# Gate and up of a gated MLP by Strassen-Winograd products: three silu products move from GpSimd to VectorE, and the weight sums are waited for at the products that use them

## Chip, cores and metric

The kernel runs on all 8 cores of one Trainium2 chip. Each core takes one batch element of 4096 tokens of width 1024 through the whole layer; the cores don't talk to each other. The metric is device microseconds of the slowest core.

## The reference, cut to what matters

The layer is an RWKV block (time mix and channel mix) with a residual and a layer norm, followed by a gated MLP whose weights are integers times 1/127. Only the MLP is touched here:

```python
gate = jnp.einsum('bsd,hd->bsh', x, wg)      # HIDDEN = 3072, DIM = 1024
up   = jnp.einsum('bsd,hd->bsh', x, wu)
h    = jax.nn.silu(gate) * up
y    = jnp.einsum('bsh,dh->bsd', h, wd)
x    = _layernorm(x + y)
```

## The kernel before

The kernel is written by hand, engine by engine: each engine runs one instruction list in the order of the code, and engines meet at semaphores (`wait_ge`, `then_inc`). The phases before the MLP (to about 1630 us) are not touched by the change.

The MLP works in four stages (`NG`) of 1024 tokens. A stage has a gate and up part and then a down part. The gate and up part has 24 blocks (`NW`), n even for 256 columns of gate and n odd for the same 256 columns of up, so that a pair of blocks gives two tiles of h, `hb[2u]` and `hb[2u+1]`. A block is a 2x2 block matrix product done with seven half-size products in place of eight (Strassen's scheme in Winograd's form). Each product is four matmuls of 128x512 (`g_product`, L1487 for all of them). Their operands are:

- seven planes of the activations in `yp`, made once for a stage;
- seven weight tiles in `ws[n % 4]`: tiles 0 to 3 are loaded (`g_load`, a DMA issued by GpSimd, L1350), and `g_combine` on VectorE makes the rest. Its first sum (L1361) writes tiles 4 and 5, its second (L1362) tile 6, and its third (L1364) overwrites tiles 0 and 3 in place. Each adds 1 to `G_wc`, so the sums of block n are done at 3n + 3.

The products are named by number: p6 reads tile 2, p2 tile 1, p1 tile 6, p7 tile 3, p3 tile 4, p5 tile 5, p4 tile 0. TensorE's order interleaves two blocks: p6(n), p3(n-1), p2(n), p5(n-1), p1(n), p4(n-1), p7(n). In the first block of a stage only p6, p2, p1, p7 stand (16 matmuls), and at the end of the part p3, p5 and p4 of the last block remain, with the first twelve matmuls of the down part put between p5 and p4.

Results leave PSUM in two steps. ScalarE copies partial results to `cp[n % 2][0..2]` (`g_q6_copy` L1593, `g_p2_copy` L1601, `g_u2_copy` L1609); p1, p5 and p3 wait for these. VectorE then finishes three quarters of the block in place: `g_c12` (L1654, after p3), `g_c22` (L1660, after p5) and `g_c21` (L1666, after p7). p4 waits for g_c12, p2 of the block after the next for g_c22, and the next p7 for g_c21. For a gate block ScalarE takes silu of the four quarters (`g_silu`, L1620) into `sg`. For an up block the silu is multiplied in: `g_h` on VectorE makes one quarter from PSUM (L1675), and `g_h_pool` on GpSimd the other three (L1475, L1478, L1481), each float32 times bfloat16 into bfloat16, 128x512. GpSimd issues the next load behind them, and in the first stage loads of the down weights too (L1354).

A PSUM bank of the four that p6 takes in turn is free when the silu (even n) or the g_h (odd n) of block n - 4 is done (`a_free`).

On VectorE a stage's first iteration has `g_apply` (L1680), the last step of the layer norm of the stage before, ahead of `g_combine` and `g_c21`. It waits for GpSimd's L1283.

Of the kernel before, what the change touches and what calls it, by code (L numbers as in the profile page):

```python
# [12 lines left out]
ALU = mybir.AluOpType  # L13
# [16 lines left out]
def build():  # L30
# [33 lines left out]
    def sem(name):  # L64
        return stack.enter_context(nc.semaphore(name))

    def sems(name, n):
        return [sem(f"{name}_{j}") for j in range(n)]

    def f32v(c0, *shape):  # L70
        n = int(np.prod(shape))
        ap = sb[:, c0:c0 + n]
        return ap.rearrange("p (a b) -> p a b", a=shape[0]) if len(shape) > 1 else ap

    def bf16v(c0, *shape):
        n = int(np.prod(shape)) // 2
        ap = sb[:, c0:c0 + n].bitcast(BF16)
        if len(shape) == 2:
            return ap.rearrange("p (a b) -> p a b", a=shape[0])
        if len(shape) == 3:  # L80
            return ap.rearrange("p (a b c) -> p a b c", a=shape[0], b=shape[1])
        return ap
# [1197 lines left out]
    def ln_rstd(e, s, own, own0):  # L1280
        e.tensor_scalar(vare[s], agg[s][:, 1:2], EPS, None, ALU.add).then_inc(own, 1)  # L1281
        e.wait_ge(own, own0 + 1)
        e.tensor_tensor(rstd[s], vare[s], mhalf[:, 0:1], ALU.pow).then_inc(own, 1)  # L1283
# [18 lines left out]
    cp = [[f32v(Y0 + 14336 + 1536 * j + 512 * a, 512) for a in range(3)] for j in range(2)]  # L1302
    sg = [[bf16v(Y0 + 17408 + 1024 * j + 256 * a, 512) for a in range(4)] for j in range(2)]
# [3 lines left out]
    G_ld, G_wc, G_wd = sems("G_ld", 4), sem("G_wc"), sem("G_wd")  # L1307
# [8 lines left out]
    NW = 2 * (HC // 2)  # L1316
    NB = NG * NW


    def done(n, p):  # L1320
        i, m = n // NW, n % NW
        before = 7 * NW * i
        if p in (6, 2, 1, 7):
            k = (6, 2, 1, 7).index(p)
            return before + (k + 1 if m == 0 else 4 + 7 * (m - 1) + (1, 3, 5, 7)[k])
        k = (3, 5, 4).index(p)
        return before + 4 + 7 * m + (k + 1 if m == NW - 1 else (2, 4, 6)[k])

    def abank(n):
        return bank[n % 4]  # L1330
# [3 lines left out]
    def cbank(n):  # L1334
        return bank[5 + n % 2]
# [3 lines left out]
    def a_free(e, n):  # L1339

        if n >= 4 and n % 2 == 0:
            e.wait_ge(G_sg, 4 * ((n - 4) // 2) + 4)
        elif n >= 4:
            e.wait_ge(G_ha, (n - 4) // 2 + 1)

    def g_load(e, n):
        if n >= 4:
            e.wait_ge(G_mm, done(n - 4, 4))
        h, u = (wg_h, wu_h)[n % 2], n % NW // 2
        e.dma_start(ws[n % 4][:, 0:4, :].rearrange("p b x -> p (b x)"), h[u]  # L1350
                    ).then_inc(G_ld[n % 4], 16)

    def g_wd_load(e, j):
        e.dma_start(wd_sb[:, 3 * j:3 * j + 3, :], wd_h.rearrange("(c p) o -> p c o", p=128)[  # L1354
            :, 3 * j:3 * j + 3, :]).then_inc(G_wd, 16)


    def g_combine(e, n):
        w = ws[n % 4]
        e.wait_ge(G_ld[n % 4], 16 * (n // 4 + 1))  # L1360
        e.tensor_tensor(w[:, 4:6, :], w[:, 0:2, :], w[:, 2:4, :], ALU.add).then_inc(G_wc, 1)  # L1361
        e.tensor_tensor(w[:, 6, :], w[:, 1, :], w[:, 2, :], ALU.add).then_inc(G_wc, 1)  # L1362
        e.wait_ge(G_wc, 3 * n + 2)
        e.tensor_tensor(w[:, 0:4:3, :], w[:, 0:3:2, :], w[:, 1:4:2, :], ALU.subtract  # L1364
                        ).then_inc(G_wc, 1)
# [79 lines left out]
    def g_gpsimd(e):  # L1445
        for i in range(NG):
            for m in range(1, NW + 1):
                p = NW * i + m - 1
                if p % 2 == 1:
                    g_h_pool(e, p)  # L1450
                if p + 4 < NB:
                    g_load(e, p + 4)
                if i == 0 and m == 1:
                    e.wait_ge(P_mm, 2 * NQ)
                    e.wait_ge(P_v, 6 * NQ)
                    e.wait_ge(P_ap, NQ)
                    e.wait_ge(P_to[0], 16 * (NQ // 2))
                if i == 0 and m % 2 == 0 and m <= 16:
                    g_wd_load(e, m // 2 - 1)
            for q in range(8):  # L1460
                t = 8 * i + q
                e.wait_ge(G_v, 4 * t + 4)
                if t >= 2:
                    e.wait_ge(G_ap, t - 1)
                ln_rstd(e, t % 2, G_pl, 2 * t)

    def g_h_pool(e, n):

        j, u = n // 2, n % NW // 2
        s, c = sg[j % 2], cp[n % 2]  # L1470
        if n >= NW and n % NW == 1:
            e.wait_ge(G_dn, 16 * (n // NW))
        e.wait_ge(G_21, n + 1)
        e.wait_ge(G_sg, 4 * j + 1)
        e.tensor_tensor(hb[2 * u + 1][:, 0:512], c[0], s[0], ALU.mult).then_inc(G_hb, 1)  # L1475
        e.wait_ge(G_12, n + 1)
        e.wait_ge(G_sg, 4 * j + 2)
        e.tensor_tensor(hb[2 * u][:, 512:1024], c[1], s[1], ALU.mult).then_inc(G_hb, 1)  # L1478
        e.wait_ge(G_22, n + 1)
        e.wait_ge(G_sg, 4 * j + 3)  # L1480
        e.tensor_tensor(hb[2 * u + 1][:, 512:1024], c[2], s[2], ALU.mult).then_inc(G_hb, 1)  # L1481


    def g_product(e, n, out, wj, yj, first):
        w = ws[n % 4]
        for c in range(4):
            ins = e.matmul(out, w[:, wj, 128 * c:128 * c + 128], yp[:, yj + c, :],  # L1487
                           start=(first and c == 0), stop=(c == 3),
                           skip_group_check=True)
        ins.then_inc(G_mm, 1)  # L1490

    def g_p6(e, n):
        e.wait_ge(G_wc, 3 * n + 3)
        i, m = n // NW, n % NW
        if m == 0:
            e.wait_ge(G_z, 4 * i + 4)
        if i == 0 and m < 4:
            q = NQ - 2 + m // 2
            e.wait_ge(P_v, 6 * q + m % 2 + 2)
        a_free(e, n)  # L1500
        if i >= 1 and m < 2:
            d = 13 + m
            e.wait_ge(G_v, 4 * (8 * (i - 1) + d // 2) + d % 2 + 1)
        g_product(e, n, abank(n), 2, YZ6, True)
# [5 lines left out]

    def g_p1(e, n):
        e.wait_ge(G_q6, n + 1)
        g_product(e, n, abank(n), 6, YZ1, False)

    def g_p7(e, n):
        if n >= 1:
            e.wait_ge(G_21, n)
        if n >= NW and n % NW == 0:
            e.wait_ge(G_v, 4 * (8 * (n // NW) - 1) + 2)
        g_product(e, n, BB, 3, YB21, True)  # L1520

    def g_p3(e, n):
# [133 lines left out]
    def g_c22(e, n):  # L1656
        c = cp[n % 2][2]
        e.wait_ge(G_mm, done(n, 5))
        e.wait_ge(G_u2, n + 1)
        e.scalar_tensor_tensor(c, cbank(n), -1.0, c, ALU.mult, ALU.add).then_inc(G_22, 1)  # L1660

    def g_c21(e, n):
        c = cp[n % 2][0]
        e.wait_ge(G_mm, done(n, 7))
        e.wait_ge(G_q6, n + 1)
        e.scalar_tensor_tensor(c, BB, 1.0, c, ALU.mult, ALU.subtract).then_inc(G_21, 1)  # L1666
# [16 lines left out]
    def g_vector(e):  # L1683

        e.wait_ge(P_mm, 2 * NQ)
        e.wait_ge(P_v, 6 * NQ)
        e.wait_ge(P_ap, NQ)
        for i in range(NG):
            for m in range(NW + 1):
                n = NW * i + m  # L1690
                if m >= 1:
                    g_c12(e, n - 1)
                    g_c22(e, n - 1)
                elif i >= 1:
                    g_apply(e, 8 * i - 1)
                if m < NW and n + 1 < NB:
                    g_combine(e, n + 1)
                if m >= 1 and (n - 1) % 2 == 1:
                    g_h(e, n - 1)
                if m < NW:  # L1700
                    g_c21(e, n)
            for q in range(8):
                t, y = 8 * i + q, yr[q % 4]
                e.wait_ge(G_r[t % 4], 16 * (t // 4 + 1))
                if t >= 2:
                    e.wait_ge(G_ap, t - 1)
                for oh in range(2):
                    d, o = 2 * q + oh, slice(oh * 512, oh * 512 + 512)
                    e.wait_ge(G_dn, 16 * i + d + 1)
                    e.scalar_tensor_tensor(y[:, o], DB[d % 3], S127 * S127, y[:, o],  # L1710
                                           ALU.mult, ALU.add).then_inc(G_v, 1)
                ln_stats(e, y, t % 2, G_v, 4 * t + 2)
                if q >= 1:
                    g_apply(e, t - 1)
                if q == 5 and i < NG - 1:
                    g_planes(e, i + 1)
        g_apply(e, NT - 1)
# [80 lines left out]
```

## Time and profile before

| | |
|---|---|
| time before, median of 3 runs | 2673.04 us (2670.63 to 2787.68) |
| the profiled execution, its time | 2671.89 us |
| the profiled execution, span of the slowest core (core 0) | 2670.0 us |
| spans of the eight cores | 2648.5 to 2670.0 us |
| mean granted TensorE clock of the cores | 0.985 to 0.986 |
| gate and up parts of the four stages on core 0 | from 1630, 1890, 2148 and 2404 us |

The span is measured from a core's first to its last instruction. "PE" is TensorE, "PEld" its weight loads, "DVE" VectorE, "ACT" ScalarE, "POOL" GpSimd. A timeline row has start, duration, engine, line, operation, and in brackets the idle time of the engine before it with what ended that. The granted clock is a share of 2.4 GHz. Matmul records are drawn with modelled ends, and a few records are missing, so a block of 28 can be counted as 27.

### The profile page before, as it was taken

Reading aid. Unit: us, or ns where it says so; the run is one execution under the profiler, and the core shown is the slowest. Engines: PE = TensorE matmul, PEld = TensorE weight load, DVE = VectorE, ACT = ScalarE, POOL = GpSimd, SP = SyncE. Lnnn points to the kernel's source line nnn. Section 1 sums busy time; section 2 is a strip of 40 time slices with the busy share of each in tenths; the row PEclk is TensorE's granted clock in tenths of the full one; section 3 lists DMA queues with packets and bytes.
Section 4 is the critical chain, followed back from the end, with each engine's and each line's share of the span. In section 5 each row is a group of like instructions: output and inputs, shape, how many; then the busy total and the mean of one; then the engine's idle time right before and its main releaser. Section 6 shows DMA issues by size and latency. Waiting matters only on the chain.

```text
span 2670.0 us, 42504 instructions; the slowest of 8 cores (2648.5 to 2670.0 us)
## 1 busy us (share of the span) xinstructions
PE 2462.1 (92%) x13499; PEld 1334.1 (50%) x13696; DVE 1600.9 (60%) x2272; ACT 1043.8 (39%) x1564; POOL 488.2 (18%) x805
## 2 busy tenths in 40 slices
PE   5999995899999999999999998889889988998898
PEld 2444443676767676764444443334333433443343
DVE  5888983688787877324454445663565356536643
ACT  5665742666666676531100002442243233313420
POOL 2132311111111110100000101331233123213321
PEclk8999998899999999999999999999999999999999
DMA  9677889565655555677666874754344344434412
GB/s 198 228 225 236 269 222 205 177 205 183 202 187 193 199 191 177 163 196 218 200 205 206 227 238 127 134 99 142 98 76 87 134 95 75 84 126 88 79 32 87
DMA packets 249835, 434.84 MB, mean 163 GB/s; under 512 B 14096, under 2 KB 118544, under 8 KB 249616
## 3 DMA queue, kind: packets, MB, share of 16 engines
q1 hardware_dynamic: 171984, 245.44, 28.2%
q0 software_dynamic: 37888, 83.89, 19.5%
q10 hardware_dynamic: 39744, 102.78, 10.5%
q8 instruction: 114, 1.87, 0.3%
q14 instruction: 105, 0.86, 0.1%
HBM read 364.95 MB, written 150.99 MB: 193 GB/s over the span
## 4 chain that ended last, share of the span: by engine, by line
PE 62%; DVE 16%; issue 9%; DMA 7%; ACT 4%; SPq 1%; ACTq 1%; DVEq 1%; POOL 0%; POOLq 0%
PE psum L1242 15%; PE psum L1487 15%; PE psum L1536 12%; PE psum L487 7%; PE psum L899 7%; DMA arena<-x 3%; DVE arena L1362 2%; DVE arena L259 2%; DMA arena<-w_d 2%; DMA w_d<-arena 2%; DVE arena L265 2%; DVE arena L974 2%; ACT arena L1620 1%; DVE arena L990 1%; DVE arena L1361 1%
## 5 line engine op out<-in xcount | busy, mean ns | idle before, releaser
L1487 PE MATMUL psum<-arena 128*128 128x512 bf16 x2634 | 600.5, 382 | 88.0 <-DVE arena L1364 62.7
L899 PE MATMUL psum<-arena 128*128 128x256 bf16 x4096 | 464.3, 274 | 39.5 <-DVE arena L974 39.4
L1487 PEld LDWEIGHTS psum<-arena 128*128 128x128 bf16 x2688 | 257.8, 98 | 429.3 <-issue 138.4
L899 PEld LDWEIGHTS psum<-arena 128*128 128x128 bf16 x4096 | 400.6, 98 | 94.4 <-issue 43.9
L1242 PE MATMUL psum<-arena 128*128 128x512 bf16 x1881 | 413.6, 379 | 2.6 <-DVE arena L1259 0.5
L487 PE MATMUL psum<-arena 128*128 128x512 bf16 x1500 | 345.9, 384 | 19.7 <-ACT arena L659 10.7
L1536 PE MATMUL psum<-arena 128*128 128x512 bf16 x1502 | 334.5, 379 | 1.8
L1593 ACT ACTIVATE arena<-psum 128x512 f32<-128x512 f32 x96 | 57.3, 597 | 642.1 <-PE psum L1487 339.7
L1242 PEld LDWEIGHTS psum<-arena 128*128 128x128 bf16 x1920 | 187.5, 98 | 225.4 <-issue 1.0
L487 PEld LDWEIGHTS psum<-arena 128*128 128x128 bf16 x1536 | 151.4, 99 | 192.1 <-issue 29.4
L1536 PEld LDWEIGHTS psum<-arena 128*128 128x128 bf16 x1536 | 149.3, 98 | 175.6
L1088 ACT ACTIVATE arena<-psum 128x1024 f32<-128x1024 f32 x128 | 130.3, 1018 | 145.1 <-PE psum L899 145.1
L259 DVE TENSOR_TENSOR_SCAN arena<-arena 128x513 f32<-128x513 f32 x128 | 149.8, 1213 | 52.9 <-DMA arena<-w_d 46.1
L1710 DVE SCALAR_TENSOR_TENSOR arena<-psum,arena 128x512 f32<-128x512 f32 x64 | 44.3, 691 | 208.7 <-PE psum L1536 208.7
L1281 POOL TENSOR_SCALAR arena<-arena 128x1 f32<-128x1 f32 x66 | 24.2, 367 | 765.0 <-DVE arena L1278 764.0
L974 DVE SCALAR_TENSOR_TENSOR arena<-psum,arena 128x1024 bf16<-128x1024 f32 x80 | 97.7, 1222 | 106.4 <-ACT arena L1088 106.1
L1654 DVE SCALAR_TENSOR_TENSOR arena<-psum,arena 128x512 f32<-128x512 f32 x96 | 66.4, 692 | 125.5 <-PE psum L1487 125.5
L1253 DVE SCALAR_TENSOR_TENSOR arena<-arena 128x1024 f32<-128x1024 f32 x32 | 39.2, 1225 | 170.3 <-DMA arena<-x 170.3
L938 PE MATMUL psum<-arena 128*128 128x512 bf16 x497 | 116.3, 388 | 18.8 <-DMA arena<-y_d 7.7
L505 DVE SCALAR_TENSOR_TENSOR arena<-arena 128x512 bf16<-128x512 f32 x192 | 130.1, 748 | 0.6
L1660 DVE SCALAR_TENSOR_TENSOR arena<-psum,arena 128x512 f32<-128x512 f32 x96 | 66.4, 692 | 98.1 <-PE psum L1487 98.1
L916 PE MATMUL psum<-arena 128*128 128x512 bf16 x496 | 109.7, 379 | 0.8
(120 smaller groups left out, 2788.7 us busy)
## 6 DMA issues: line engine op xcount, KB each, us to landing
w_d<-arena SPq DMA_DIRECT2D x96, 512.0 KB, 5.4
arena<-w_d SPq DMA_DIRECT2D x64, 768.0 KB, 6.0
arena<-x SPq DMA_DIRECT2D x68, 512.0 KB, 8.1
fk_d<-arena ACTq DMA_DIRECT2D x128, 256.0 KB, 3.2
arena<-fk_d SPq DMA_DIRECT2D x32, 1024.0 KB, 8.3
arena<-wg POOLq DMA_DIRECT2D x48, 512.0 KB, 5.1
arena<-wu POOLq DMA_DIRECT2D x48, 512.0 KB, 5.1
x_tm<-arena ACTq DMA_DIRECT2D x32, 512.0 KB, 2.9
```

Source lines behind the costliest of these rows:

```text
L259: e.tensor_tensor_scan(AB[:, a, 0:513], dw[:, b:b + 1].to_broadcast([128, 513]), w[:, a, 7:520], 0.0, ALU.mult, ALU.add).then_inc(W_sc, 1)
L487: ins = e.matmul(bank[n % 6], w_sb[p][oc // 4][:, kc, oc % 4 * 128:oc % 4 * 128 + 128], mx[p][:, kc, :], start=(kc == 0), stop=(kc == DC - 1))
L505: e.scalar_tensor_tensor(mx[p][:, dc, :], dn[:, dc, :], P["tm" + p][:, dc:dc + 1], xn[:, dc, 0:512], ALU.mult, ALU.add).then_inc(done, 1)
L899: ins = e.matmul(fkb[2 * (g % 2) + j // 2][:, :, j % 2, :], fwk_sb[g][:, kc, j * 128:j * 128 + 128], mk2[i % 2][:, kc, :], start=(kc == 0) ...
L916: ins = e.matmul(bank[6 - 2 * q + oh], mr2[i % 2][:, kc, q * 128:q * 128 + 128], fwr_sb[:, kc, oh * 512:oh * 512 + 512], start=(kc == 0), ...
L938: ins = e.matmul(out_bank(i, q, oh), yc2[i % 2][:, kc, q * 128:q * 128 + 128], wo_sb[:, kc, oh * 512:oh * 512 + 512], start=(kc == 0), sto ...
L974: e.scalar_tensor_tensor(fst[n % 4], ps[:, b:b + 2, :].rearrange("p b x -> p (b x)"), 0.0, rt2[n % 2], ALU.max, ALU.mult).then_inc(C_sv, 1)
L1088: e.activation(rt2[n % 2], ps[:, b:b + 2, :].rearrange("p b x -> p (b x)"), AF.Relu).then_inc(C_re, 1)
L1242: ins = e.matmul(bank[2 * s + oh], fkq[q % 4][:, fc, :], fwv_sb[:, fc, oh * 512:oh * 512 + 512], start=(fc == 0), stop=(fc == FC - 1))
L1487: ins = e.matmul(out, w[:, wj, 128 * c:128 * c + 128], yp[:, yj + c, :], start=(first and c == 0), stop=(c == 3), skip_group_check=True)
L1536: ins = e.matmul(DB[(2 * (t % 8) + oh) % 3], hb[hc][:, 128 * (t % 8):128 * (t % 8) + 128], wd_sb[:, hc, 512 * oh:512 * oh + 512], start=(h ...
L1654: e.scalar_tensor_tensor(c, abank(n), -1.0, c, ALU.mult, ALU.add).then_inc(G_12, 1)
```

## The change

1. `g_combine` makes tile 6 first, then tiles 4 and 5, then tiles 0 and 3.
2. `g_p6` waits for the load in place of all three sums; `g_p1` waits for the first sum (3n + 1), `g_p7` for all three (3n + 3). `g_p3`, `g_p5` and `g_p4` come behind that p7.
3. GpSimd's three products go to VectorE, as `g_h_21`, `g_h_12` and `g_h_22`: the first ahead of g_c12 of an up block, the second between g_c12 and g_c22, the third behind g_c22, ahead of g_h.
4. On VectorE `g_combine` of the next block stands behind `g_c21` of this block, in place of between g_c22 and g_h.

```diff
     def g_combine(e, n):
         w = ws[n % 4]
         e.wait_ge(G_ld[n % 4], 16 * (n // 4 + 1))
+        e.tensor_tensor(w[:, 6, :], w[:, 1, :], w[:, 2, :], ALU.add).then_inc(G_wc, 1)
         e.tensor_tensor(w[:, 4:6, :], w[:, 0:2, :], w[:, 2:4, :], ALU.add).then_inc(G_wc, 1)
-        e.tensor_tensor(w[:, 6, :], w[:, 1, :], w[:, 2, :], ALU.add).then_inc(G_wc, 1)
         e.wait_ge(G_wc, 3 * n + 2)
...
-                if p % 2 == 1:
-                    g_h_pool(e, p)
                 if p + 4 < NB:
                     g_load(e, p + 4)
...
     def g_p6(e, n):
-        e.wait_ge(G_wc, 3 * n + 3)
+        e.wait_ge(G_ld[n % 4], 16 * (n // 4 + 1))
...
     def g_p1(e, n):
         e.wait_ge(G_q6, n + 1)
+        e.wait_ge(G_wc, 3 * n + 1)
...
     def g_p7(e, n):
...
+        e.wait_ge(G_wc, 3 * n + 3)
         g_product(e, n, BB, 3, YB21, True)
...
+                up = m >= 1 and (n - 1) % 2 == 1
+                if up:
+                    g_h_21(e, n - 1)
                 if m >= 1:
                     g_c12(e, n - 1)
-                    g_c22(e, n - 1)
                 elif i >= 1:
                     g_apply(e, 8 * i - 1)
-                if m < NW and n + 1 < NB:
-                    g_combine(e, n + 1)
-                if m >= 1 and (n - 1) % 2 == 1:
+                if up:
+                    g_h_12(e, n - 1)
+                if m >= 1:
+                    g_c22(e, n - 1)
+                if up:
+                    g_h_22(e, n - 1)
                     g_h(e, n - 1)
                 if m < NW:
                     g_c21(e, n)
+                if m < NW and n + 1 < NB:
+                    g_combine(e, n + 1)
```

VectorE, one pair of blocks in the first stage, before (g_c12 is L1654, g_c22 L1660, g_c21 L1666, g_h L1675, the sums L1361, L1362, L1364):

```order
L1654 SCALAR_TENSOR_TENSOR arena<-psum,arena 128x512 [waits G_mm,G_p2]
L1660 SCALAR_TENSOR_TENSOR arena<-psum,arena 128x512 [waits G_mm,G_u2]
L1361 TENSOR_TENSOR arena<-arena 128x1024 [waits G_ld_3]
L1362 TENSOR_TENSOR arena<-arena 128x512
L1364 TENSOR_TENSOR arena<-arena 128x2x512 [waits G_wc]
L1675 SCALAR_TENSOR_TENSOR arena<-psum,arena 128x512 [waits G_mm,G_sg]
L1666 SCALAR_TENSOR_TENSOR arena<-psum,arena 128x512 [waits G_mm,G_q6]
L1654 SCALAR_TENSOR_TENSOR arena<-psum,arena 128x512 [waits G_mm,G_p2]
```

And now (g_c12 is L1662, g_c22 L1668, g_c21 L1674, g_h L1683, the moved products L1473, L1480, L1487; L1361 is now the sum of tile 6 and L1362 that of tiles 4 and 5):

```order
L1361 TENSOR_TENSOR arena<-arena 128x512 [waits G_ld_2]
L1362 TENSOR_TENSOR arena<-arena 128x1024
L1364 TENSOR_TENSOR arena<-arena 128x2x512 [waits G_wc]
L1473 TENSOR_TENSOR arena<-arena 128x512 [waits G_21,G_sg]
L1662 SCALAR_TENSOR_TENSOR arena<-psum,arena 128x512 [waits G_mm,G_p2]
L1480 TENSOR_TENSOR arena<-arena 128x512 [waits G_12,G_sg]
L1668 SCALAR_TENSOR_TENSOR arena<-psum,arena 128x512 [waits G_mm,G_u2]
L1487 TENSOR_TENSOR arena<-arena 128x512 [waits G_22,G_sg]
L1683 SCALAR_TENSOR_TENSOR arena<-psum,arena 128x512 [waits G_mm,G_sg]
L1674 SCALAR_TENSOR_TENSOR arena<-psum,arena 128x512 [waits G_mm,G_q6]
L1361 TENSOR_TENSOR arena<-arena 128x512 [waits G_ld_3]
```

The sums now stand behind g_c21, which waits for the last product of a block, and three operations more stand between the sums and the next g_c21 in every second block.

TensorE, one block before, from p6 (first row) to p7 (last row; every product is one matmul with its waits and three more, which are left out where they would only repeat):

```order
L1487 MATMUL psum<-arena 128x512 [waits G_wc,G_sg]
...
L1487 MATMUL psum<-arena 128x512 [waits G_22]
...
L1487 MATMUL psum<-arena 128x512 [waits G_q6]
...
L1487 MATMUL psum<-arena 128x512 [waits G_12]
...
L1487 MATMUL psum<-arena 128x512 [waits G_21]
```

And now (products are L1493):

```order
L1493 MATMUL psum<-arena 128x512 [waits G_ld_2,G_sg]
...
L1493 MATMUL psum<-arena 128x512 [waits G_22]
...
L1493 MATMUL psum<-arena 128x512 [waits G_q6,G_wc]
...
L1493 MATMUL psum<-arena 128x512 [waits G_12]
...
L1493 MATMUL psum<-arena 128x512 [waits G_21,G_wc]
```

The order of the matmuls is the same; the wait for the sums (`G_wc`) has left the first product and stands at the fifth and the seventh.

## Rows read from the trace of the kernel before

**Rows 1.** The page, part 1: busy time, share of the span, instructions.

```profile
PE 2462.1 (92%) x13499; PEld 1334.1 (50%) x13696; DVE 1600.9 (60%) x2272; ACT 1043.8 (39%) x1564; POOL 488.2 (18%) x805
```

**Rows 2.** Waits of PE, 1630 to 2590 us: waiter, releaser, total us, times, longest.

```profile
PE psum L1487 <- DVE arena L1364: 62.7, 46, 3.4
PE psum L1487 <- ACT arena L1620: 11.8, 43, 0.4
PE psum L1487 <- ACT arena L1593: 7.0, 1, 7.0
```

**Rows 3.** Timeline of PE in the first stage: start, duration us, instructions, idle before.

```profile
1704.51 6.20 PE L1487 MATMUL psum<-arena 128*128 128x512 bf16 x28 [0.26 <-ACT arena L1620]
1711.94 6.20 PE L1487 MATMUL psum<-arena 128*128 128x512 bf16 x27 [1.22 <-DVE arena L1364]
1718.40 6.20 PE L1487 MATMUL psum<-arena 128*128 128x512 bf16 x28 [0.26 <-ACT arena L1620]
```

**Rows 4.** Timeline of the other engines, 1704 to 1719 us.

```profile
1708.91 0.68 DVE L1361 TENSOR_TENSOR arena<-arena 128x1024 bf16<-128x1024 bf16 x1
1709.20 1.41 POOL L1481 TENSOR_TENSOR arena<-arena 128x512 bf16<-128x512 f32 x1 [0.57 <-DVE arena L1660]
1709.51 1.38 DVE L1362 TENSOR_TENSOR arena<-arena 128x512 bf16<-128x512 bf16 x1
...
1710.99 0.69 DVE L1364 TENSOR_TENSOR arena<-arena 128x1024 bf16<-128x1024 bf16 x1
...
1711.60 0.68 DVE L1675 SCALAR_TENSOR_TENSOR arena<-psum,arena 128x512 bf16<-128x512 f32 x1
...
1714.00 0.69 DVE L1654 SCALAR_TENSOR_TENSOR arena<-psum,arena 128x512 f32<-128x512 f32 x1 [1.11 <-PE psum L1487]
...
1716.93 0.42 DVE L1362 TENSOR_TENSOR arena<-arena 128x512 bf16<-128x512 bf16 x1
...
1717.46 0.69 DVE L1364 TENSOR_TENSOR arena<-arena 128x1024 bf16<-128x1024 bf16 x1
1717.58 0.59 ACT L1620 ACTIVATE arena<-psum 128x512 bf16<-128x512 f32 x1
...
1718.32 0.69 DVE L1666 SCALAR_TENSOR_TENSOR arena<-psum,arena 128x512 f32<-128x512 f32 x1 [0.17 <-PE psum L1487]
```

**Rows 5.** Groups by line over the span: count, busy us, mean ns, idle before.

```profile
L1475 POOL TENSOR_TENSOR arena<-arena 128x512 bf16<-128x512 f32 x48 | 55.2, 1150 | 54.6 <-DVE arena L1666 54.6
L1481 POOL TENSOR_TENSOR arena<-arena 128x512 bf16<-128x512 f32 x48 | 66.4, 1384 | 25.2 <-DVE arena L1660 25.2
L505 DVE SCALAR_TENSOR_TENSOR arena<-arena 128x512 bf16<-128x512 f32 x192 | 130.1, 748 | 0.6
```

**Rows 6.** Busy time by stretch: four bodies' sum; last head, three heads' sum.

```profile
sum 618.05, PE 549.01 PEld 237.99 DVE 393.16 ACT 250.21 POOL 217.45; mean PE 137.25 PEld 59.50 DVE 98.29 ACT 62.55 POOL 54.36
...
2404.47:2420.86 16.39, 12.53 (x45) 4.75 (x44) 9.04 (x16) 5.62 (x10) 1.58 (x3) 0.79 0.39 128
sum 46.78, PE 35.35 PEld 13.70 DVE 27.11 ACT 16.86 POOL 4.69; mean PE 11.78 PEld 4.57 DVE 9.04 ACT 5.62 POOL 1.56
```

The bodies are the windows 1648.80:1803.11, 1905.74:2060.41, 2162.80:2317.16 and 2420.86:2575.57, each from the start of block 2 of a stage to the first matmul of the down part; the heads are 1890.43:1905.74, 2147.72:2162.80 and 2404.47:2420.86, blocks 0 and 1. Columns of a window: length, busy time (instructions) of PE, PEld, DVE, ACT, POOL, granted clock, DMA share, GB/s.

**Rows 7.** Timeline of PE and VectorE at the head of the second stage.

```profile
1890.43 3.81 PE L1487 MATMUL psum<-arena 128*128 128x512 bf16 x16
...
1894.68 0.81 DVE L1680 TENSOR_SCALAR arena<-arena 128x1024 f32<-128x1024 f32 x1 [0.88 <-POOL arena L1283]
1895.41 0.69 DVE L1361 TENSOR_TENSOR arena<-arena 128x1024 bf16<-128x1024 bf16 x1
...
1897.59 7.89 PE L1487 MATMUL psum<-arena 128*128 128x512 bf16 x27 [3.35 <-DVE arena L1364]
```

**Rows 8.** Busy time from 1250 to 1600 us, columns as in rows 6.

```profile
1250.00:1600.00 350.00, 348.26 (x1620) 159.91 (x1652) 159.06 (x207) 12.06 (x15) 24.38 (x56) 1.00 0.69 216
```

**Rows 9.** Busy time of one pair of blocks; DMA to landing, 1640 to 1760 us.

```profile
1704.51:1718.40 13.89, 12.36 (x55) 5.32 (x57) 8.88 (x14) 5.62 (x10) 5.57 (x7) 1.00 0.75 133
...
arena<-wg POOLq DMA_DIRECT2D x9, 512.0 KB, 6.3
```

More of the change, by code:

```diff
@@ L1465, in g_gpsimd, with g_h_21 @@
                 ln_rstd(e, t % 2, G_pl, 2 * t)
-    def g_h_pool(e, n):
+    def g_h_21(e, n):
         j, u = n // 2, n % NW // 2
@@ L1475, in g_h_pool, with g_h_12 @@
         e.tensor_tensor(hb[2 * u + 1][:, 0:512], c[0], s[0], ALU.mult).then_inc(G_hb, 1)
+    def g_h_12(e, n):
+        j, u = n // 2, n % NW // 2
+        s, c = sg[j % 2], cp[n % 2]
         e.wait_ge(G_12, n + 1)
@@ L1478, in g_h_pool, with g_h_22 @@
         e.tensor_tensor(hb[2 * u][:, 512:1024], c[1], s[1], ALU.mult).then_inc(G_hb, 1)
+    def g_h_22(e, n):
+        j, u = n // 2, n % NW // 2
+        s, c = sg[j % 2], cp[n % 2]
         e.wait_ge(G_22, n + 1)
```

## Prediction

> **What bounds the kernel now.** I read the page's first part first: TensorE is busy for 92% of the span and VectorE for 60% [rows 1], so only time in which TensorE waits can be won. Next the table of who waited for whom, for TensorE in the gate and up stages: 62.7 us on VectorE's L1364, 11.8 us on ScalarE's L1620, 7.0 us once on L1593 [rows 2]. L1364 is the third weight sum of g_combine, and g_p6 waits for all three before a block's first product.
>
> The timeline gives the pattern. I call the 28 matmuls of g_p6(n) to g_p7(n) block n. One block starts at 1704.51, the next at 1711.94, the next at 1718.40 [rows 3]: 13.89 us for two, and pairs repeat. Twenty-eight matmuls are drawn as 6.20 us, the last as 0.379: (6.20 - 0.379) / 27 = 0.2156 us each. A block without waits is 28 x 0.2156 = 6.04, a pair 12.07, so each pair loses 1.82: 7.43 - 6.04 = 1.39 in front of an odd block, 6.46 - 6.04 = 0.42 in front of an even one.
>
> Why: VectorE works in order. The sums for the next block come behind g_c22, which waits for the fourth of seven products, so they end only when the block is over. In front of the odd block L1364 starts at 1710.99 and ends at 1711.68, and the matmul starts 0.26 later [rows 3, 4]. Here L1362 took 1.38 us against 0.42 in the other block: it started at 1709.51 while GpSimd's L1481 was under way, and ended 0.28 after it [rows 4]. In front of the even block L1364 ends at 1718.15, and PE starts 0.25 later; the view names ScalarE's L1620, which ended at 1718.17, but the silu that g_p6 of an even block waits for is four blocks old. So both waits are g_combine's, and the 11.8 us belong to it too.
>
> **The change, part by part.**
>
> *The waits.* g_p6 and g_p2 read weights as loaded and wait for no sum. g_p1, fifth in the block, needs the first sum; g_p7, the last, all three. Slots, from the block's start: p6 0, p3 0.86, p2 1.72, p5 2.59, p1 3.45, p4 4.31, p7 5.17.
>
> *VectorE's new order* is g_c21, then g_combine, then g_c12. Starts follow from rows 4: g_c21 starts 0.34 behind the slot of the last p7 (1718.32 against 1704.51 + 13.89 - 0.42 = 1717.98); a 0.69 us operation gives way to the next after 0.61 (1710.99, 1711.60); the 0.42 us sum lasts 0.42 - 0.08 = 0.34; the second sum lasts 0.68 (L1361); one that waits for a result of VectorE itself starts 0.10 after it (1716.93 + 0.42, 1717.46); a product's result starts VectorE 0.33 after its slot (1714.00 = 1711.94 + 1.73 + 0.33). So: g_c21 0.34, first sum 0.95, second 1.29, third 2.07, next operation 2.68. The first sum reaches TensorE at 0.95 + 0.42 + 0.26 = 1.63, slot 3.45; the third at 3.02, slot 5.17. Both are hidden behind p6, p3 and p2.
>
> *What is queued behind them* is g_c12, for which p4 waits at 4.31. In an odd block g_c12 starts at 2.68: 2.68 + 0.69 + 0.26 = 3.63, in time. In an even block the product g_h_21 stands ahead of it, and this is the tightest place.
>
> *Three products moved from GpSimd,* 48 times each. No row has a tensor_tensor of float32 and bfloat16 on VectorE. Bounds: above, GpSimd's own 1.15 us for it [rows 5]; below, the 0.42 us of the bfloat16 sum. Nearest are VectorE's operations over 512 columns with float32 operands: 0.68 for L1675 [rows 4], 0.748 for L505, which reads SBUF alone as the new ones do [rows 5]. I take 0.69, that is 0.61 to the next start. With it g_c12 of an even block starts at 3.29 and reaches TensorE at 4.24, slot 4.31: 0.07 to spare. At 0.748 it is 4.30, still in time. Behind it g_h_12 starts at 4.08, g_c22 4.69, g_h_22 5.48, g_h 6.09, and g_c21 of the next block 6.70 instead of 6.38. That lateness of 0.32 is in the odd block, where g_c12 then reaches TensorE at 3.95 against 4.31. VectorE's sum over a pair is 6 x 0.61 + 2 x 1.73 + 4 x 0.61 = 9.56 of 12.07, so it catches up. A c22 result is needed only by p2 of the block after the next.
>
> *What leaves GpSimd:* 48 x (1.15 + 1.15 + 1.38) us of work (L1478 is like L1475 [rows 5]), and with it the stretched L1362. The loads (L1350) come a little sooner; one may start once p4 of its buffer's last block is done, 18.1 - 5.2 = 12.9 us before its first use, and takes 6.3 us to land even in the first stage [rows 9].
>
> *Sum, bodies.* Blocks 2 to 23 of a stage and the eight matmuls of p3 and p5 behind them are 624 matmuls, 134.5 us; four are 538.1. The four windows hold 618.05 [rows 6]. Gain 79.9.
>
> *Sum, heads of stages 2 to 4.* Here block 1 waited 3.35 us, and the 28 matmuls behind took 7.89 instead of 6.20 [rows 7], since the granted clock fell after the wait, for some matmuls to 1.2 GHz: the window of the fourth stage's head shows 0.79 [rows 6]. Block 0 is only 16 matmuls, 3.45 us. Before, the sums stood behind g_apply; now g_c21 stands there too, but TensorE has p6, p3, p2 and p5 to do. g_apply starts at 1894.68, and the next operation could start at 1895.41, 0.73 later: g_c21 there, first sum 1896.02, second 1896.36, third 1897.14, g_c12 1897.75. It reaches TensorE at 1898.70; p4's slot is 1893.88 + 4.31 = 1898.19. A stall of 0.5 remains, short enough that I keep the upper clock level. A head is then 3.45 + 6.04 + 0.51 = 10.0; three are 30.0 against 46.78 [rows 6]. Gain 16.8.
>
> *Sum, first head.* The 7.0 us wait on L1593 [rows 2] is the first copy of the stage, behind the layer norm before it; it stays. Only the 0.42 in front of block 2 goes.
>
> *Tails* do not wait now. There p4 comes behind p3, p5 and twelve matmuls of the down projection, at 4.31 again, with g_c12 at 4.24; g_h, with all three products ahead of it, reaches TensorE at 6.09 + 0.69 + 0.26 = 7.04, and the matmuls that need it come at 7.33. Nothing.
>
> Gain 79.9 + 16.8 + 0.4 = 97.1. Of the 79.9, 4 x (11 x 1.39 + 10 x 0.42) = 78.0 are the gaps named above; the other 1.9 are small waits of other kinds, which I leave in. So 97.1 - 1.9 = 95, and the forecast is 2671.9 - 95 = **2577 us**. The profiled execution (2671.89) and the median (2673.04) differ by 1.2 us, nothing here.
>
> **The rivals.**
>
> *B. The products cost more on VectorE.* At 1.15 us g_c12 of the even block is 0.39 late, the odd block's g_c21 is 1.31 late, and its g_c12 reaches TensorE 0.63 late: 1.02 per pair, 49 us over 48, **2626**. For: the only row of this operation is 1.15. Against: L505 and L1675.
>
> *C. DMA holds the first stage,* where the down weights are loaded too. Share 0.75 in a pair of 13.89 us [rows 9] becomes 0.86 in 12.07. If eight pairs with such loads keep their pace, 8 x 1.82 = 15 us stay: **2592**. Against: 12.9 us of lead for 6.3.
>
> *D. Denser matmuls lower the granted clock in the product stages,* the way to a slower kernel. They hold 2688 x 0.2156 = 579.5 us of matmul. The gain of 95 is eaten at a mean clock of 579.5 / 674.5 = 0.86; at the 0.79 of the worst head [rows 6] 154 us are lost: **2731**, slower by 2.2%. Against: from 1250 to 1600 us TensorE is 99.5% busy at clock 1.00, on a chip whose eight cores do the same work [rows 8]. So the upper level, 2.4 GHz, is held when TensorE does not wait, and what fell, fell after waits. The Trainium skill, "TensorE: Matmul & The Clock Gate", section "Seeing it yourself", warns that the clock drops to 13/16 once three cores of a die run dense matmuls; estimated by that, the product stages would lose 579.5 x 3/13 = 134 us and the kernel would take 2711. This trace does not show that limit in its dense stretch.
>
> *E. The wait only moves* from p6 to p1 or p4, as the sums now stand behind g_c21: **2672**. The first sum would have to be 1.8 us later than worked out before TensorE even begins to wait.
>
> **Chances.** Forecast (A) 0.77, B 0.09, C 0.07, E 0.04, D 0.03. 2% is 53 us, so within 2% reaches down to 2619; that is about what a measurement can tell from no change. A, C and two thirds of B are faster: 0.90. A third of B and E are the same: 0.07. D is slower: 0.03. The range starts at 2566, some ten below the forecast, for waits that I left in and durations that shrink without GpSimd; it ends at 2612, which holds C and the larger part of B.
>
> **What would show it.** Right: starts of consecutive blocks 6.04 us apart, idle of PE on VectorE under 10 us in all, L1362's long form gone, new products at 0.68 to 0.75 with g_c12 ending before 4.05 in even blocks, heads of about 10 us at full clock. Wrong: PE waiting at p4 on g_c12 (B), loads landing over 12 us after issue (C), a granted clock under 0.9 in the bodies (D), PE waiting on the first sum (E).

## Result, and the profile after

| | before | changed | ratio, 95% interval |
|---|---|---|---|
| first measurement, executions that count | 2670.63, 2673.04 us | 2599.62, 2599.85 us | 0.973 [0.9688, 0.9772] |
| repetition, one chip, median of those that count | 2673.8 us (10) | 2579.8 us (4; 2577.2 to 2582.4) | 0.9647 [0.9632, 0.9662] |
| mean span of a core in the repetition | 2661.4 us | 2567.6 us | 0.9648 |

The kernel is faster by 2.7% in the first measurement and by 3.5% in the repetition; the forecast was 2577 us, 3.6%. An execution counts here unless one die is over 1% longer than the other at a lower granted clock, or it is over 1.5% longer than the fastest of its kernel: two of the four executions of the changed kernel in the first measurement (2877.47 and 2960.88 us) do not count. The median of all four is 2738.66 us. The profile of the first measurement is of the one with 2877.47 us: cores 0, 1, 6 and 7 are at 0.81 from about 50 us, the other four from 1130 to 1200 us, all ahead of any changed code. So the rows below are of the repetition.

The page's first part, changed kernel. It answers to [rows 1]:

```profile
PE 2457.9 (95%) x13696; PEld 1339.5 (52%) x13696; DVE 1639.4 (64%) x2416; ACT 1049.8 (41%) x1564; POOL 309.7 (12%) x661
```

TensorE's busy time is within 4 us of before, in a span shorter by 92 us: what went is idle time. VectorE has 38 us more, GpSimd 178 us less.

Who PE waited for, 1500 to 2580 us, against [rows 2]:

```profile
PE psum L1493 <- ACT arena L1601: 7.1, 1, 7.1
PE psum L1493 <- DVE arena L1662: 0.3, 1, 0.3
```

The 62.7 us on the third sum and the 11.8 us that the view had put down to ScalarE's silu are both gone: both were waits for the sums. Left is the copy at the first head. PE's timeline, against [rows 3, 7] (now one row holds 668 matmuls, heads and all):

```profile
1632.84 1.89 PE L1493 MATMUL psum<-arena 128*128 128x512 bf16 x8
1641.83 145.46 PE L1493 MATMUL psum<-arena 128*128 128x512 bf16 x660 [7.10 <-ACT arena L1601]
...
1874.44 144.71 PE L1493 MATMUL psum<-arena 128*128 128x512 bf16 x668
```

668 x 0.2156 = 144.0, so the second stage's products wait 0.5 us in all. The stages by window, each from its first matmul (in the first stage from the ninth) to the down part, against [rows 6]:

```profile
1641.83:1787.12 145.29, 145.29 (x660) 65.29 (x661) 110.79 (x185) 69.99 (x121) 18.59 (x31) 0.98 0.79 145
1874.44:2018.99 144.55, 144.41 (x669) 65.24 (x668) 114.32 (x191) 69.77 (x121) 13.37 (x25) 1.00 0.53 96
2106.31:2251.35 145.04, 144.63 (x669) 65.16 (x668) 114.22 (x191) 69.71 (x121) 13.37 (x25) 1.00 0.54 96
2338.67:2483.22 144.55, 144.41 (x670) 65.20 (x668) 114.16 (x190) 68.84 (x120) 11.49 (x22) 1.00 0.49 88
sum 579.43, PE 578.75 PEld 260.89 DVE 453.49 ACT 278.30 POOL 56.82; mean PE 144.69 PEld 65.22 DVE 113.37 ACT 69.58 POOL 14.21
```

Before, the first stage's ninth matmul started at 1638.86 (PE's timeline of the kernel before):

```profile
1638.86 1.01 PE L1487 MATMUL psum<-arena 128*128 128x512 bf16 x2 [7.01 <-ACT arena L1593]
```

The same stretches were then 46.78 + 618.05 us [rows 6] and, from there to block 2 of the first stage, 1648.80 - 1638.86 = 9.94: 674.8 in all. Now 579.4: **95.3 us** less (slowest core against slowest core), where the steps of the forecast gave 95. The first row has a clock of 0.98 and 145.29 us for 660 matmuls, 3 us more than 660 x 0.2156: it follows the wait of 7.1 us, as it did before. VectorE's timeline over a pair, against [rows 4]:

```profile
1701.13 0.69 DVE L1674 SCALAR_TENSOR_TENSOR arena<-psum,arena 128x512 f32<-128x512 f32 x1 [1.90 <-PE psum L1493]
1701.74 0.41 DVE L1361 TENSOR_TENSOR arena<-arena 128x512 bf16<-128x512 bf16 x1
...
1702.07 0.68 DVE L1362 TENSOR_TENSOR arena<-arena 128x1024 bf16<-128x1024 bf16 x1
1702.86 0.69 DVE L1364 TENSOR_TENSOR arena<-arena 128x1024 bf16<-128x1024 bf16 x1
1703.47 0.68 DVE L1473 TENSOR_TENSOR arena<-arena 128x512 bf16<-128x512 f32 x1
...
1704.07 0.68 DVE L1662 SCALAR_TENSOR_TENSOR arena<-psum,arena 128x512 f32<-128x512 f32 x1
1704.93 0.69 DVE L1480 TENSOR_TENSOR arena<-arena 128x512 bf16<-128x512 f32 x1 [0.17 <-DVE arena L1662]
...
1706.39 0.69 DVE L1487 TENSOR_TENSOR arena<-arena 128x512 bf16<-128x512 f32 x1 [0.17 <-DVE arena L1668]
...
1707.60 0.68 DVE L1674 SCALAR_TENSOR_TENSOR arena<-psum,arena 128x512 f32<-128x512 f32 x1
...
1713.22 0.69 DVE L1674 SCALAR_TENSOR_TENSOR arena<-psum,arena 128x512 f32<-128x512 f32 x1 [1.90 <-PE psum L1493]
```

The pair takes 1713.22 - 1701.13 = 12.09 us (13.89 before; 12.07 of pure matmul). If the even block starts 0.34 ahead of the first row, as the forecast had it, that is at 1700.79, and g_c12 (L1662) starts 3.28 into it. The new products take 0.68 to 0.69, and L1362's 1.38 is gone.

### The profile page after: what moved, and what is told of

It is laid out like the page before. It is cut to its first block, busy times and chain, and to the rows that moved or that the text cites. A ratio compares the mean times of both kernels' runs of the same rounds, so it can differ in the third digit from the quotient of the medians.

```text
span 2875.5 us, 42696 instructions; the slowest of 8 cores (2816.1 to 2875.5 us)
## 1 busy us (share of the span) xinstructions
PE 2745.6 (95%) x13499; PEld 1415.7 (49%) x13696; DVE 1649.4 (57%) x2416; ACT 1044.4 (36%) x1564; POOL 310.8 (11%) x661
## 4 chain that ended last, share of the span: by engine, by line
PE 75%; DVE 9%; DMA 6%; issue 5%; ACT 3%; SPq 1%; ACTq 1%; DVEq 0%; POOL 0%; POOLq 0%
PE psum L1493 24%; PE psum L1242 17%; PE psum L1544 14%; PE psum L899 9%; PE psum L487 7%; DMA arena<-x 4%; DVE arena L259 2%; DMA arena<-w_d 1%; DVE arena L974 1%; DVE arena L265 1%; PE psum L1227 1%; DMA w_d<-arena 1%; DVE arena L990 1%; PE psum L916 1%; PE psum L473 1%
## 5 line engine op out<-in xcount | busy, mean ns | idle before, releaser
L1493 PE MATMUL psum<-arena 128*128 128x512 bf16 x2634 | 704.6, 437 | 11.8 <-ACT arena L1601 6.8
L1242 PE MATMUL psum<-arena 128*128 128x512 bf16 x1881 | 501.9, 436 | 3.5
L899 PE MATMUL psum<-arena 128*128 128x256 bf16 x4096 | 470.8, 276 | 32.7 <-DVE arena L974 32.7
L1493 PEld LDWEIGHTS psum<-arena 128*128 128x128 bf16 x2688 | 292.5, 109 | 422.5 <-issue 422.4
L899 PEld LDWEIGHTS psum<-arena 128*128 128x128 bf16 x4096 | 404.1, 99 | 90.5 <-issue 37.3
L1544 PE MATMUL psum<-arena 128*128 128x512 bf16 x1502 | 405.3, 436 | 3.0
L487 PE MATMUL psum<-arena 128*128 128x512 bf16 x1500 | 346.6, 385 | 19.7 <-ACT arena L659 11.8
L1242 PEld LDWEIGHTS psum<-arena 128*128 128x128 bf16 x1920 | 208.5, 109 | 292.8 <-issue 292.8
L1601 ACT ACTIVATE arena<-psum 128x512 f32<-128x512 f32 x96 | 57.3, 597 | 691.9 <-issue 370.3
L1544 PEld LDWEIGHTS psum<-arena 128*128 128x128 bf16 x1536 | 166.0, 109 | 228.8 <-issue 228.8
L487 PEld LDWEIGHTS psum<-arena 128*128 128x128 bf16 x1536 | 151.5, 99 | 192.7 <-issue 30.0
L1725 DVE SCALAR_TENSOR_TENSOR arena<-psum,arena 128x512 f32<-128x512 f32 x64 | 44.2, 691 | 280.2 <-PE psum L1544 280.2
L1674 DVE SCALAR_TENSOR_TENSOR arena<-psum,arena 128x512 f32<-128x512 f32 x96 | 66.3, 691 | 138.9 <-PE psum L1493 138.9
L938 PE MATMUL psum<-arena 128*128 128x512 bf16 x497 | 119.1, 394 | 21.7 <-DMA arena<-y_d 10.4
L916 PE MATMUL psum<-arena 128*128 128x512 bf16 x496 | 112.6, 386 | 0.9
L1617 ACT ACTIVATE arena<-psum 128x512 f32<-128x512 f32 x96 | 57.3, 597 | 116.1 <-PE psum L1493 116.1
```

Source lines behind the costliest of these rows:

```text
L487: ins = e.matmul(bank[n % 6], w_sb[p][oc // 4][:, kc, oc % 4 * 128:oc % 4 * 128 + 128], mx[p][:, kc, :], start=(kc == 0), stop=(kc == DC - 1))
L899: ins = e.matmul(fkb[2 * (g % 2) + j // 2][:, :, j % 2, :], fwk_sb[g][:, kc, j * 128:j * 128 + 128], mk2[i % 2][:, kc, :], start=(kc == 0) ...
L916: ins = e.matmul(bank[6 - 2 * q + oh], mr2[i % 2][:, kc, q * 128:q * 128 + 128], fwr_sb[:, kc, oh * 512:oh * 512 + 512], start=(kc == 0), ...
L938: ins = e.matmul(out_bank(i, q, oh), yc2[i % 2][:, kc, q * 128:q * 128 + 128], wo_sb[:, kc, oh * 512:oh * 512 + 512], start=(kc == 0), sto ...
L1242: ins = e.matmul(bank[2 * s + oh], fkq[q % 4][:, fc, :], fwv_sb[:, fc, oh * 512:oh * 512 + 512], start=(fc == 0), stop=(fc == FC - 1))
L1544: ins = e.matmul(DB[(2 * (t % 8) + oh) % 3], hb[hc][:, 128 * (t % 8):128 * (t % 8) + 128], wd_sb[:, hc, 512 * oh:512 * oh + 512], start=(h ...
```

## Experiments

Times below are of the slowest core in the executions that count; "core mean" is the mean span of all their cores with a granted clock above 0.98.

**The changed kernel again.**

> The changed kernel, unchanged. Theory W (the waits went as worked out, and a loss of TensorE's clock on some cores takes part of the gain back): cores with a mean granted clock of 0.985 or more span about 2563 us on average (before 2657, so 94 less), PE waits under 5 us in the product stages apart from the 7 us at the first head, heads of about 10 us; the slowest core is one whose clock is lower, and its span is longer than the others' by what the clock explains. Rival R (waits were left over or are new): cores at full clock stay above 2570 us too, and PE's waits for DVE or ACT add to 20 us.

Measured: 0.9647 [0.9632, 0.9662], core mean 2567.6 against 2661.4 of before, 93.8 us less. R is out: PE's waits are the two rows above. W holds for the waits; its other half did not show here, as no core that counts has a clock under 0.984 and the slowest is at 2577 to 2582.

**The waits and the order alone.**

```diff
                 if up:
-                    g_h_21(e, n - 1)
...
-                    g_h_12(e, n - 1)
...
-                    g_h_22(e, n - 1)
                     g_h(e, n - 1)
...
     def g_gpsimd(e):
...
+                if p % 2 == 1:
+                    g_h_21(e, p)
+                    g_h_12(e, p)
+                    g_h_22(e, p)
                 if p + 4 < NB:
                     g_load(e, p + 4)
```

> Waits and VectorE's order as changed, but the three silu products stay on GpSimd. Theory W: the first of them now runs beside the second weight sum and stretches it by up to 1 us, so g_c12 of every second block comes about 0.25 us late for p4: 48 x 0.25 = 12 us of the 95 are lost; cores at full clock span 2570 to 2580 us. Rival M (the move of the products brings most of the gain): cores at full clock stay above 2620 us. Rival N (the move was free and brings nothing): 2563 us.

Measured: 2586.9 us in both executions that count, core mean 2575.2, that is 86.2 us less than before and 7.6 more than the changed kernel. VectorE and GpSimd in an even block:

```profile
1701.85 0.69 DVE L1678 SCALAR_TENSOR_TENSOR arena<-psum,arena 128x512 f32<-128x512 f32 x1 [1.90 <-PE psum L1497]
...
1702.76 1.15 POOL L1477 TENSOR_TENSOR arena<-arena 128x512 bf16<-128x512 f32 x1 [0.83 <-DVE arena L1678]
1702.79 1.67 DVE L1362 TENSOR_TENSOR arena<-arena 128x1024 bf16<-128x1024 bf16 x1
...
1705.17 0.68 DVE L1666 SCALAR_TENSOR_TENSOR arena<-psum,arena 128x512 f32<-128x512 f32 x1
...
1714.11 0.69 DVE L1678 SCALAR_TENSOR_TENSOR arena<-psum,arena 128x512 f32<-128x512 f32 x1 [1.90 <-PE psum L1497]
```

The second sum (L1362 here) starts just behind GpSimd's product and takes 1.67 us where it took 0.68 above; the pair is 1714.11 - 1701.85 = 12.26 against 12.09, and 0.17 x 48 = 8 us. So M and N are out: waits and order carry nine tenths of the gain (86.2 of 93.8), and the move keeps GpSimd from stretching a sum that stands ahead of g_c12. The collision was not peculiar to the old order; it took another sum.

**The products alone.**

```diff
     def g_p6(e, n):
-        e.wait_ge(G_ld[n % 4], 16 * (n // 4 + 1))
+        e.wait_ge(G_wc, 3 * n + 3)
...
                 if up:
                     g_h_22(e, n - 1)
+                if m < NW and n + 1 < NB:
+                    g_combine(e, n + 1)
+                if up:
                     g_h(e, n - 1)
                 if m < NW:
                     g_c21(e, n)
-                if m < NW and n + 1 < NB:
-                    g_combine(e, n + 1)
```

The order of the sums is that of before too, and g_p1 and g_p7 don't wait for them.

> The three products on VectorE, each in its new place among g_c12, g_c22 and g_h, but the sums in their old order and place (behind g_c22 and the third product, ahead of g_h and g_c21) and the wait for all three at p6. Theory W: in front of odd blocks the sums end at 6.92, so 1.2 us of wait stay of 1.39, and 0.42 stays in front of even ones: 0.17 x 48 = 8 us gained; cores at full clock span about 2648 us, heads as before. Rival M: 2600 us or less.

Measured: 2670.7 us, ratio 0.9986 [0.9976, 0.9997], core mean 2658.9, 2.5 us less than before. PE:

```profile
1700.27 6.20 PE L1493 MATMUL psum<-arena 128*128 128x512 bf16 x28 [1.22 <-DVE arena L1364]
1706.73 6.20 PE L1493 MATMUL psum<-arena 128*128 128x512 bf16 x28 [0.26 <-ACT arena L1626]
1714.06 6.20 PE L1493 MATMUL psum<-arena 128*128 128x512 bf16 x28 [1.13 <-DVE arena L1364]
```

M is out. The stretched sum is gone here too (L1362 at 0.42), but the products now stand ahead of the sums, and each waits for VectorE's own result 0.17 us, so the sums end almost as late: 13.79 for a pair against 13.89. I had worked out 8 us and got 2.5.

**One more operation on VectorE, ahead of g_c12 or behind g_c22.** `dummy` multiplies 128x512 float32 of a scratch buffer by itself.

```diff
                 if up:
+                    dummy(e)
                     g_h_21(e, n - 1)
```

> The changed kernel with one more VectorE operation, a float32 tensor_tensor of 128x512 on a scratch buffer that nothing reads, ahead of the first product (g_h_21) of every second block: 48 in all. Theory W (g_c12 of that block had 0.07 us to spare, and order decides): it comes 0.61 later, so p4 waits 0.54 us: 48 x 0.54 = 26 us more than the changed kernel, about 2606 us. Rival B (VectorE has 2.5 us free in a pair of 12.07, so it can hold one more operation): no change, 2580 us.

```diff
                 if m >= 1:
                     g_c22(e, n - 1)
+                if m >= 1 and not up:
+                    dummy(e)
```

> The same extra operation, 48 times, but behind g_c22 of the other blocks (those without products), where VectorE waits some 1.9 us for the last product. Theory W: hidden, 2580 us within 0.2%. Rival (VectorE's load counts wherever it stands): the same cost as in the experiment with the operation ahead, 26 us.

Measured, on one chip with the changed kernel at a core mean of 2563.5: ahead 2582.1 (+18.6 us), behind 2564.1 (+0.6). VectorE's busy time grew alike, from 1641.5 us to 1666.3 and 1668.1. PE with the operation ahead, and VectorE beside it:

```profile
1710.56 12.25 PE L1497 MATMUL psum<-arena 128*128 128x512 bf16 x56 [0.23 <-DVE arena L1666]
1723.03 12.25 PE L1497 MATMUL psum<-arena 128*128 128x512 bf16 x56 [0.23 <-DVE arena L1666]
...
1721.00 0.68 DVE L1467 TENSOR_TENSOR arena<-arena 128x512 f32<-128x512 f32 x1
...
1722.20 0.68 DVE L1666 SCALAR_TENSOR_TENSOR arena<-psum,arena 128x512 f32<-128x512 f32 x1
```

A pair is 12.47 us, 0.38 more, once each pair, at g_c12 (L1666). So the place decides and not the load, as W has it; the rivals of both runs are out. The size was 26 and is 18.6: g_c12 ends at 1722.88 and the matmul starts at 1723.03, 0.15 later, where I had taken 0.26 from the start of a block. The slack at p4 was not 0.07 us but 0.61 - 0.38 = 0.2.

**The first head.** The changed kernel's last wait is ScalarE's, in the first stage: the first copies stand behind its wait for the last layer norm and three DMA issues.

```diff
     def p_scalar(e):
         for q in range(NQ):
             s = q % 2
+            if q == NQ - 1:
+                g_q6_copy(e, 0)
+                g_p2_copy(e, 0)
             e.wait_ge(P_ap, q + 1)
```

and g_scalar leaves these two out.

> The changed kernel, and ScalarE makes the first two copies of the first product stage (after p6 and p2 of block 0) ahead of its wait for the last layer norm and its DMA issues, not behind them. Theory: the 7.1 us for which PE waits at the head of the first stage shrink to 1 or 2 us (p4 of block 0 then waits for g_c12, as the sums of block 1 and g_c21 stand behind the layer norm on VectorE), and the clock stays at its upper level: 6 to 9 us off, about 2572 us. Rival: the wait only moves to VectorE's g_c21 or sums, and less than 2 us come off.

Measured: core mean 2559.5, 4.0 us less than the changed kernel on that chip, where 6 to 9 were expected, and 2572.4 us in the one execution with every clock above 0.98, against 2572.9 to 2576.1. PE's waits on an undisturbed core:

```profile
PE psum L1496 <- ACT arena L1620: 3.6, 1, 3.6
PE psum L1496 <- ACT arena L1604: 0.4, 1, 0.4
PE psum L1496 <- DVE arena L1665: 0.3, 1, 0.3
```

Half the wait moved to the third copy (L1620), behind the same DMA issues. I had overlooked that p3 needs it; neither the theory nor its rival, which named VectorE, was right. So all four copies that blocks 0 and 1 need went ahead (`g_u2_copy(e, 0)` and `g_q6_copy(e, 1)` too):

> As the experiment with the first two copies early, and the third copy of block 0 and the first of block 1 too stand ahead of ScalarE's wait for the last layer norm and its DMA issues. Theory: the wait of 3.6 us for the third copy goes; p4 of block 0 waits about 1.2 us for g_c12, which stands behind the layer norm and the sums on VectorE; the clock stays at its upper level; 7 to 8 us less than the changed kernel on cores at full clock (about 2556 us on average against 2563.5), slowest core 2565 to 2570. Rival: the silus of block 0, now later than the copies of block 1, hold the next blocks, and no more than the 4 us of the two-copy version come off.

> The changed kernel beside it, on the same chip: cores at full clock span 2563 to 2568 us on average, the slowest 2573 to 2583.

Measured on one chip: core mean 2556.1 against 2563.0 of the changed kernel, 2569.3 us against 2574.6 for the slowest core; 6.9 and 5.3 us off. PE's waits:

```profile
PE psum L1498 <- DVE arena L1667: 1.2, 2, 1.0
PE psum L1498 <- ACT arena L1606: 0.4, 1, 0.4
```

That is the wait for g_c12 as expected, 1.0 for 1.2. This version is the fastest, 0.9598 [0.9527, 0.9669] of before. Two of the six executions of before in that ratio have the lowered pair of cores that comes next, and none of this version; without them it is 2668.8 to 2671.6 us before and 2568.3 to 2571.1 now, a ratio of 0.962.

**The lowered clock of the first measurement.**

> The changed kernel unchanged, for the lower clock of one pair of cores in the first measurement (0.976 on two cores, span 26 us above the others). Theory C (chance of that chip and time): as in the repetition, every core of a counted run at 0.984 or more, slowest core 2577 to 2583 us. Rival D (denser products bring it about): it comes again in at least a quarter of the counted runs of the changed kernel and in none of the kernel before.

Measured: 0.9633 [0.9582, 0.9684]. Of the five executions of the changed kernel that count, three have every core above 0.98 (2572.9, 2575.0 and 2576.1 us) and two have one pair at 0.975 to 0.978 (2593.2 and 2594.0). But so has the kernel before, on the same chip: five of ten, 2686.4 to 2697.2 us against 2668.5 to 2674.4. So D is out: the lowered pair is no effect of the change. C's own forecast, every core at 0.984 or more and the slowest at 2577 to 2583, failed too; and it is not a matter of the chip alone, as the chip of the repetition, where none of 14 counted executions had such a pair, had it later in two of six of the kernel before. The profile shows where it happens. Spans and clocks of the cores, then the same windows on core 4 and on core 0:

```profile
core 0: 2560.7 us, clock 0.987
...
core 4: 2591.4 us, clock 0.976
core 5: 2586.5 us, clock 0.975
core 6: 2573.5 us, clock 0.987
```

```profile
core 4: us, PE busy (x) PEld busy (x) DVE busy (x) ACT busy (x) POOL busy (x), PEclk, DMA share, GB/s
100.00:200.00 100.00, 99.29 (x406) 46.75 (x413) 78.89 (x100) 51.18 (x74) 17.27 (x33) 0.81 0.59 179
...
1900.00:2450.00 550.00, 546.56 (x2587) 252.31 (x2638) 365.83 (x602) 209.87 (x351) 51.53 (x94) 1.00 0.49 105
...
core 0: us, PE busy (x) PEld busy (x) DVE busy (x) ACT busy (x) POOL busy (x), PEclk, DMA share, GB/s
100.00:200.00 100.00, 98.57 (x495) 49.49 (x494) 88.53 (x113) 66.31 (x97) 24.64 (x46) 1.00 0.75 241
```

Between 100 and 200 us core 4 does 406 matmuls to core 0's 495, 1400 us ahead of the changed code; its clock is 0.81 or 0.82 from about 50 to 220 us, and so is core 5's. From 1900 to 2450 us it is 1.00. The pair ends 24 and 28 us behind the mean of the other six.

## Why the prediction was right, and where it missed

- *What bounds, and both waits as g_combine's.* Shown: moving the waits and the sums alone takes 86 us off, and no wait on ScalarE's silu is left. Rival E, that the wait only moves, is out with it.
- *Hidden behind p6, p3 and p2.* Shown: no row in which PE waits for a sum.
- *New products at 0.69.* Measured 0.684 to 0.692. Rival B is out.
- *VectorE's chain in the even block.* g_c12 at 3.29 was 3.28. Behind it I was early: g_h_12 4.14 for 4.08, g_h_22 5.60 for 5.48, the next g_c21 6.81 for 6.70, since g_h_12 and g_h_22 start 0.17 behind the result that they wait for, not 0.10. And g_c12's result reaches p4 in 0.15, not 0.26. The two errors are opposite, and neither reached a slot. I had carried 0.10 and 0.26 over from operations with other waits: the third sum waits for one semaphore and starts after 0.10, g_h_12 for two and starts after 0.17; p4 waits for one, the old p6 for two. So a late g_c12 costs less than worked out, and the slack at p4 was 0.2 us in place of 0.07.
- *Bodies, heads, first head.* 95.3 us for 95. The three later stages gave 510.5 - 434.1 = 76.4 (heads and bodies of before against the last three windows) where my terms made 75.5: the stall of 0.5 and the small waits that I left in are 0.5 to 1.0 us a stage together. The first stage gave 19.0 for 19.7. That the total meets the forecast to 0.3 us is in part luck, as these two miss by 0.9 and 0.7 us in opposite directions.
- *Rival C.* Out, but not because the queues are less full than worked out. The share of a pair is 0.90, above the 0.86 of the estimate, and the products run through it:

```profile
1700.79:1712.88 12.09, 12.09 (x58) 5.49 (x57) 9.62 (x16) 5.74 (x11) 1.84 (x4) 1.00 0.90 158
```

- *The clock: the step that failed.* I put the difference between executions at nothing ("differ by 1.2 us, nothing here") and carried the clock of the one profile, 0.985, through to the slowest core of every execution. A lower clock came in only as the rival D, brought about by denser products, at 0.03. Two things were missing. First, in the two counted executions of the first measurement, 2599.6 and 2599.9 us, 22.7 us over the forecast, one pair of cores is at 0.976 and the other six cores are at 2551.5 to 2574.3 us. The kernel before has such a pair in 7 of its 28 counted executions, but in neither of those known at the time; the changed kernel has it in 4 of 13. It costs the slowest core 17 to 28 us, and where it was profiled the clock is at 0.81 for about 170 us of the early phases. Second, the other two executions, 2877.5 and 2960.9 us, have a die or both at a mean clock of 0.83 to 0.88, and with them the median is 2738.66, outside the range. This too the kernel before does, up to 3083 us in the repetition, and the 2787.68 us in my own table of the time before should have warned me. No term of the sum stood for either. What brings a clock down stays open.
- *Mechanism D.* In the repetition's rows the three later product stages hold 1.00 at 99.7% busy or more, so dense products alone do not bring the clock down. But the reason that I gave, that the upper level is held when TensorE does not wait and that what fell, fell after waits, does not hold in general. In the profiled execution of the version with two early copies (2663.2 us, not counted), core 2 is at 1.00 through the products of the second stage, and falls to 0.81 in the down part behind them, at about 2080 us, out of work that keeps it 99% busy:

```profile
1858.00:2002.00 144.00, 143.18 (x654) 64.95 (x666) 113.92 (x191) 69.76 (x121) 13.37 (x25) 1.00 0.52 96
2053.00:2075.00 22.00, 21.89 (x108) 10.21 (x109) 9.86 (x15) 1.02 (x1) 3.03 (x4) 1.00 0.31 121
2092.00:2115.00 23.00, 22.82 (x87) 9.42 (x88) 16.34 (x27) 9.43 (x17) 2.27 (x4) 0.81 0.53 138
```

  Executions that do not count are 9 of 22 of the changed kernel and 13 of 41 of the kernel before. That is too few to say whether the change makes them more frequent, so this weaker form of D stays open. By the rule of the Trainium skill, "TensorE: Matmul & The Clock Gate", section "Seeing it yourself", dense matmuls on three cores of a die bring the whole die to 13/16. The level agrees with the 0.81 of these rows. The condition does not: between 1100 and 1200 us of the kernel before all eight cores are 99.5% busy or more at 1.00, and the 0.81 of core 4 comes to two cores of its die and goes again.

## What to carry to other kernels

When one wait holds the first of several steps, ask which step needs which part of what is waited for: here the order on the waited-for engine and the place of the wait gave 86 us, while taking work off the colliding engine alone gave 2.5. An engine's free time says little; an operation of 0.6 us cost 0.4 ahead of the one result that the bound engine takes next, and nothing behind g_c22 of the other blocks, where that engine waits in any case. And the slowest of eight cores has a spread of its own: look at clock and span of every core before reading a difference of 1% as the kernel's.

## What the chip showed that I had not expected

- A bfloat16 sum with two SBUF inputs on VectorE loses about 1 us beside a product of GpSimd (1.15 us alone): 0.42 became 1.38 [rows 4], and 0.68 became 1.67 in the run with the waits alone. Operations that read one input from PSUM kept 0.68 to 0.69 beside GpSimd's in that run.
- A lowered clock in units of two neighbouring cores (0 and 1, 2 and 3, 4 and 5, or 6 and 7), in the kernel before and in the changed one. In the two executions of this kind that were profiled it is 0.81 from about 50 to 220 us. What sets it off stays open.
- The time from a result to what waits for it goes with the number of semaphores in the wait, in the rows read here. On VectorE it is 0.10 us with one (the third sum) and 0.17 with two (g_h_12). To TensorE it is 0.14 or 0.15 with one (p4 behind g_c12; p1 of the first block before, behind ScalarE's copy) and 0.24 to 0.28 with two (the old p6; p1 of the first block now). No run changed the number alone, so this is a reading and not shown.
